# Another order of the steps on all four compute engines of a two-stream, two-model kernel

## What was changed

Only the table `ORDER` is changed: the steps of all four engines are the same ones in another sequence. Among others, TensorE takes slot 1's first transpose (`1turn_x`) after two projections of slot 0 instead of four; VectorE takes slot 1's first normalisation after one `sumsq` of slot 0 instead of two, and its `unit`, `cos` and `sumsq` steps stand in other pairs; GpSimd's `sin` and `split_...` steps are woven in another way. The beginnings of the old and new sequences (GpSimd's whole):

```diff
--- before.py
+++ after.py
 ORDER = {
     "PE": """
-        0turn_x 0qk011 0qk000 0qk010 0qk001 1turn_x 0v00 1qk010 1qk001 1qk000 0v01 0turn_qk001 1v00 0fw_q 1fw_q
-        0turn_qk000 0turn_qk010 0turn_qk011 0sim000 0sim010 1v01 1turn_qk001 1turn_qk000 0sim001 0turn_p000 1qk011
-        0sim011 0pv000 1turn_qk010 1sim000 0turn_p001 0turn_p011 0turn_p010 1sim001 0pv010 0pv011 0pv001 1turn_qk011
-        0turn_o001 1turn_p000 0turn_o000 1sim010 0turn_o010 0turn_o011 0wo00 1turn_p001 1sim011 1pv001 1pv000 0fw_turn
-        0wo01 1turn_o000 0turn_h00 1turn_p010 1turn_p011 1turn_o001 0turn_h01 1pv010 1pv011 1fw_turn 1turn_o010 1wo00
...
+        0turn_x 0qk001 0qk000 1turn_x 0qk010 0qk011 0v00 1qk000 1qk010 0fw_q 1fw_q 0v01 1v00 1qk001 0turn_qk001 1v01
+        0turn_qk000 1qk011 0sim000 1turn_qk000 0turn_qk011 0turn_qk010 0sim001 0sim011 0sim010 1turn_qk001 0turn_p011
+        0turn_p001 1sim000 0turn_p000 1sim001 0pv011 0pv000 0turn_p010 1turn_qk011 0pv001 0pv010 1turn_qk010 0turn_o011
+        0turn_o001 0turn_o000 1sim011 0wo00 1sim010 0turn_o010 1turn_p001 0wo01 0fw_turn 0turn_h00 1turn_p011
+        1turn_p000 0turn_h01 0fw_up 1turn_p010 1pv001 0turn_hn0 1turn_o001 1pv010 1pv000 0gate_hi02 0gate02 1pv011
...
     "DVE": """
-        0moments01 0normed0 0hT_high 0sumsq011 1moments01 0sumsq010 1normed0 0sumsq001 1hT_high 0cos000 0sumsq000
-        0unit001 0unit010 0cos001 0cos010 0unit011 1sumsq001 1sumsq000 0cos011 1cos000 1sumsq010 1unit001 0unit000
-        0max000 1cos001 0fw_norm 1unit010 0max001 1cos010 0max011 0max010 1sumsq011 1unit000 1unit011 1max000 1cos011
-        0mean001 0mean000 0mean011 1max001 0mean010 0fw_unit 1max010 0h2_high00 1max011 1mean000 1mean001 0h2_high01
-        0moments10 0moments11 1mean010 0normed1 1mean011 1h2_high00 0hn_lo0 0fw_act 1moments10 0product02 0product00
-        1h2_high01 0product01 0x_high 0x_lo 0res 1moments11 0sumsq101 1normed1 0unit101 0cos101 1hn_lo0 1fw_act
-        0sumsq100 1product02 1product00 1product01 0sumsq111 0cos100 1x_high 1x_lo 0unit111 1res 0sumsq110 0cos111
-        0unit110 1sumsq101 0cos110 1sumsq100 1cos100 0unit100 0max100 1unit101 1cos101 0max101 0max111 1sumsq110
-        0max110 1sumsq111 1unit110 1unit111 1cos110 1cos111 0mean101 0mean110 0mean100 0mean111 1unit100 1max100
-        1max101 1max111 0h2_high10 1max110 0h2_high11 0moments20 0moments21 0normed2 0hn_lo1 1mean111 1mean101
-        0product12 0product10 0product11 1mean100 1mean110 0moments31 1h2_high10 0normed3 1moments20 1h2_high11 0x1b
-        1moments21 0y_lo 1normed2 0values 0compress 0route 1hn_lo1 0combine 0top0 1product12 1product10 1product11
-        0top1 0top2 1moments31 1x1b 0acc 1normed3 0add0 0top3 0top4 0top5 1compress 1values 1y_lo 1route 0top6 0add1
-        0top7 0top8 1combine 0add2 1top0 1top1 1top2 1acc 0mix0 1add0 1top3 0mix1 1add1 1top4 1top5 1top6 1top7 1top8
-        0att 0add3 1add2 1mix0 0add4 1mix1 0add5 1att 1add3 1add4 0add6 1add5 1add6 0add7 1add7""",
+        0moments01 0normed0 0hT_high 1moments01 0sumsq001 1normed0 0unit001 0cos000 0cos001 0sumsq000 1hT_high
+        0sumsq011 0sumsq010 1sumsq000 0unit011 1cos000 1sumsq010 0fw_norm 0unit010 0cos011 1sumsq001 0cos010 0unit000
+        1unit001 0max000 1cos001 0max001 0max011 1sumsq011 1unit000 1unit011 0max010 1cos011 1unit010 1cos010 0mean000
+        0mean011 0mean001 1max000 1max001 0mean010 1max011 0h2_high00 0fw_unit 1max010 0h2_high01 0moments10 0moments11
+        0normed1 1mean001 0hn_lo0 1mean010 0fw_act 0product02 1mean011 1mean000 0product00 0product01 0x_high 0x_lo
+        0res 0sumsq110 0sumsq100 1h2_high00 0unit110 1moments10 1h2_high01 1moments11 0cos110 1normed1 0sumsq101
+        0cos100 1hn_lo0 0unit101 1fw_act 0cos101 1product02 0sumsq111 1product00 1product01 0unit100 1x_high 0unit111
+        1res 1x_lo 0max101 0cos111 0max100 1sumsq101 1sumsq111 1sumsq100 1unit101 0max110 1cos101 0max111 0mean100
+        1unit111 1cos111 0mean101 1sumsq110 1cos100 1unit110 1cos110 0mean111 0mean110 0h2_high10 1unit100 1max100
+        1max101 0moments20 1max111 1max110 0h2_high11 0moments21 0normed2 1mean101 1mean100 0hn_lo1 1mean111 1mean110
+        0product12 0product10 0product11 1h2_high10 1moments20 0moments31 1h2_high11 0normed3 1moments21 0x1b 1normed2
+        0values 0route 1hn_lo1 0compress 0y_lo 1product12 1product10 1product11 0combine 0top0 1moments31 0top1
+        1normed3 0acc 0top2 0top3 0add0 1values 1x1b 1route 1compress 1combine 1y_lo 0add1 0top4 0top5 1top0 0top6
+        0top7 1acc 0top8 0add2 1top1 1top2 1add0 0mix0 0mix1 1add1 1top3 1top4 1top5 1top6 1top7 0att 0add3 1add2 1top8
+        0add4 1mix0 1mix1 0add5 1att 1add3 0add6 1add4 1add5 1add6 0add7 1add7""",
     "Activation": """
-        0root0 0hT_low 0xT 0squares011 0squares010 0raw_q0 1root0 0squares001 0squares000 0inv_norm011 1hT_low
-        0inv_norm001 0v_out00 1xT 0inv_norm000 0inv_norm010 1raw_q0 1squares001 0v_out01 1squares000 0qkT001
-        1inv_norm001 1squares010 1v_out00 0qkT000 1fw_sq 0fw_sq 0qkT010 0qkT011 1v_out01 0exp000 1inv_norm010
-        1inv_norm000 0fw_root 0pT000 1squares011 1qkT000 1qkT001 0exp001 0exp011 0exp010 1inv_norm011 0pT011 0pT010
-        0pT001 1exp000 1qkT010 1qkT011 0oT000 0oT001 1exp001 1pT001 1pT000 0oT010 0oT011 0h2_low00 1exp010 0fw_qT
...
+        0root0 0xT 0hT_low 0squares001 1root0 0inv_norm001 0raw_q0 0squares000 0squares011 1hT_low 0squares010 1xT
+        1squares000 0v_out00 0inv_norm011 1squares010 1raw_q0 1fw_sq 1v_out00 0fw_sq 1squares001 1inv_norm000
+        0inv_norm000 0inv_norm010 0v_out01 0qkT001 0qkT000 1v_out01 1squares011 1inv_norm001 1qkT000 0qkT011
+        1inv_norm010 0qkT010 0exp000 0exp001 0exp011 1inv_norm011 1qkT001 0pT001 0pT011 0fw_root 0pT000 0exp010 0pT010
+        1qkT011 1qkT010 0oT001 0oT000 1exp001 0oT011 1exp000 0h2_low00 0oT010 1exp011 0h2_low01 0fw_qT 1exp010 1pT011
...
     "Pool": """
-        0sin001 0sin000 0sin010 0sin011 1sin000 0split_gate11 1sin001 0split_gate10 1sin010 1sin011 0split_gate01
-        0split_qkv1 0split_qkv2 0split_qkv0 0split_gate00 0split_up0 0split_up7 0split_up3 0sin101 0split_up4 0sin100
-        0sin111 0split_up5 0split_up6 0sin110 1sin100 1sin101 0split_up1 0split_up2 0load_w 1sin110 1sin111 0causal0
-        0causal1 0sparse1 1causal0 0sparse0 1causal1 1sparse0 1sparse1""",
+        0sin001 0sin000 0sin011 1sin000 0split_gate00 0sin010 0split_qkv2 1sin001 0split_gate11 1sin011 1sin010
+        0split_qkv1 0split_gate01 0split_gate10 0split_qkv0 0split_up5 0split_up0 0split_up1 0split_up2 0split_up3
+        0split_up4 0sin100 0sin110 0sin101 0split_up7 0split_up6 0sin111 1sin101 1sin100 0load_w 1sin111 1sin110
+        1causal1 1causal0 0causal1 0causal0 0sparse0 0sparse1 1sparse0 1sparse1""",
 }
```

More of the change, by code:

```diff
@@ L55 @@
[L55 to L68, removed]
-    "DVE": """
-        0moments01 0normed0 0hT_high 0sumsq011 1moments01 0sumsq010 1normed0 0sumsq001 1hT_high 0cos000 0sumsq000
-        0unit001 0unit010 0cos001 0cos010 0unit011 1sumsq001 1sumsq000 0cos011 1cos000 1sumsq010 1unit001 0unit000
-        0max000 1cos001 0fw_norm 1unit010 0max001 1cos010 0max011 0max010 1sumsq011 1unit000 1unit011 1max000 1cos011
-        0mean001 0mean000 0mean011 1max001 0mean010 0fw_unit 1max010 0h2_high00 1max011 1mean000 1mean001 0h2_high01
-        0moments10 0moments11 1mean010 0normed1 1mean011 1h2_high00 0hn_lo0 0fw_act 1moments10 0product02 0product00
-        1h2_high01 0product01 0x_high 0x_lo 0res 1moments11 0sumsq101 1normed1 0unit101 0cos101 1hn_lo0 1fw_act
-        0sumsq100 1product02 1product00 1product01 0sumsq111 0cos100 1x_high 1x_lo 0unit111 1res 0sumsq110 0cos111
-        0unit110 1sumsq101 0cos110 1sumsq100 1cos100 0unit100 0max100 1unit101 1cos101 0max101 0max111 1sumsq110
-        0max110 1sumsq111 1unit110 1unit111 1cos110 1cos111 0mean101 0mean110 0mean100 0mean111 1unit100 1max100
-        1max101 1max111 0h2_high10 1max110 0h2_high11 0moments20 0moments21 0normed2 0hn_lo1 1mean111 1mean101
-        0product12 0product10 0product11 1mean100 1mean110 0moments31 1h2_high10 0normed3 1moments20 1h2_high11 0x1b
-        1moments21 0y_lo 1normed2 0values 0compress 0route 1hn_lo1 0combine 0top0 1product12 1product10 1product11
-        0top1 0top2 1moments31 1x1b 0acc 1normed3 0add0 0top3 0top4 0top5 1compress 1values 1y_lo 1route 0top6 0add1
-        0top7 0top8 1combine 0add2 1top0 1top1 1top2 1acc 0mix0 1add0 1top3 0mix1 1add1 1top4 1top5 1top6 1top7 1top8
-        0att 0add3 1add2 1mix0 0add4 1mix1 0add5 1att 1add3 1add4 0add6 1add5 1add6 0add7 1add7""",
@@ L85 @@
-    "Activation": """
-        0root0 0hT_low 0xT 0squares011 0squares010 0raw_q0 1root0 0squares001 0squares000 0inv_norm011 1hT_low
-        0inv_norm001 0v_out00 1xT 0inv_norm000 0inv_norm010 1raw_q0 1squares001 0v_out01 1squares000 0qkT001
-        1inv_norm001 1squares010 1v_out00 0qkT000 1fw_sq 0fw_sq 0qkT010 0qkT011 1v_out01 0exp000 1inv_norm010
```

(33 more changed lines are left out.)

## The computation

```python
def reference(x, ...):
    xn = _layernorm(x)
    x = x + _L0_attn_ref(xn, ...) + _L0_ffn_ref(xn, ...)
    xn = _layernorm(x)
    return x + _L1_attn_ref(xn, ...) + _L1_ffn_ref(xn, ...)

def _layer(x, ...):                    # two of these in _L0_ffn_ref
    q, k, v = split(shift_token(x) @ wqkv)            # 8 heads of 64
    q, k = rotary_xpos(l2norm(q) * qs, l2norm(k) * ksc)   # t*cos + rotate_half(t)*sin
    x = x + local_attention(q, k, v) @ wo             # window of 64
    h = layernorm(shift_token(x)) @ w1 + b1
    a, g = split(h)
    return x + (a * gelu(g)) @ w2 + b2

def _L0_attn_ref(x, ...):              # 256 tokens are one chunk: only the first weights are used
    q = l2_normalize(heads(rms_norm(x @ wq.T)))
    return W1 @ (silu(W0 @ q) * (W2 @ q))
```

## The kernel as it stood

| | before |
|---|---|
| time, median of 3 runs | 228.21 us (227.25 to 234.08) |
| profiled execution's own time | 228.44 us |
| its span, slowest core (core 6) | 226.6 us |
| spans of the eight cores | 221.7 to 226.6 us |
| TensorE busy | 208.3 us (92%) |
| VectorE busy | 172.0 us (76%) |
| ScalarE busy | 128.0 us (56%) |
| GpSimd busy | 59.3 us (26%) |
| mean granted clock of TensorE, core 6 | 0.845 |
| chain that ended last | TensorE 57%, VectorE 30%, issue 6%, ScalarE 2% |

### Its profile

The page is one execution under the profiler, slowest core; times in us unless marked ns, Lnnn a source line. Parts: engine busy times, 40 slices in busy tenths (PEclk is TensorE's granted clock), DMA queues, the critical chain, the costliest instruction groups (busy, mean ns, idle before and its releaser), DMA issues.

```text
span 226.6 us, 4482 instructions; the slowest of 8 cores (221.7 to 226.6 us)
## 1 busy us (share of the span) xinstructions
PE 208.3 (92%) x1540; PEld 174.7 (77%) x1540; DVE 172.0 (76%) x532; ACT 128.0 (56%) x331; POOL 59.3 (26%) x66
## 2 busy tenths in 40 slices
PE   3869997999996998997999999979999999999994
PEld 3623856688794876886788888858999999998994
DVE  2299998397979679899889757689789799965322
ACT  2265545476653676773871776547646584747260
POOL 0636471109215005274534000001000630080000
PEclk9986886588888888886788888886889999999999
DMA  6999941000640000011127000000000000000001
GB/s 142 306 294 333 345 140 24 0 3 0 208 166 0 3 1 0 19 32 24 25 81 292 3 0 1 3 0 0 3 0 1 3 0 1 4 0 3 0 0 49
DMA packets 5541, 14.22 MB, mean 63 GB/s; under 512 B 477, under 2 KB 3343, under 8 KB 5135
## 3 DMA queue, kind: packets, MB, share of 16 engines
q1 hardware_dynamic: 4655, 7.66, 11.0%
q0 software_dynamic: 576, 5.68, 7.2%
q10 hardware_dynamic: 288, 0.59, 1.3%
HBM read 12.60 MB, written 0.26 MB: 57 GB/s over the span
## 4 chain that ended last, share of the span: by engine, by line
PE 57%; DVE 30%; issue 6%; ACT 2%; DMA 1%; POOL 1%; DVEq 0%; POOLq 0%; ACTq 0%
PE ps L958 46%; PE ps L961 6%; PE ps L965 6%; DVE bufC L649 4%; DVE bufB L649 3%; DVE qk_n L759 3%; DVE ssq L670 2%; DVE bufB L654 2%; DVE newt L649 2%; DMA ident<-in_ident 1%; DVE newt L668 1%; DVE top L654 1%; DVE fast L894 1%; DVE ssq L787 1%; DVE qk_n L760 1%
## 5 line engine op out<-in xcount | busy, mean ns | idle before, releaser
L401 POOL TENSOR_TENSOR bufA<-bufB,tab_sin 128x512 f32<-128x512 f32 x16 | 22.6, 1420 | 54.4 <-DVE bufB L649 50.7
L602 ACT ACTIVATE qkT<-ps,small 128x256 f32<-128x256 f32 x64 | 25.4, 477 | 12.7 <-PE ps L958 12.6
L958 PE MATMUL ps<-m_w,qkT 128*128 128x128 f32 x256 | 31.7, 281 | 0.1
L958 PEld LDWEIGHTS ps<-m_w,qkT 128*128 128x128 f32 x256 | 30.2, 196 | 0.7 <-DVE fast L894 0.5
L958 PEld LDWEIGHTS ps<-qkT 64*64 64x64 f32 (+1 forms) x192 | 17.8, 178 | 7.0 <-issue 6.6
L958 PE MATMUL ps<-qkT 64*64 64x128 f32 (+1 forms) x192 | 21.8, 317 | 0.0
L958 PE MATMUL ps<-x_hi,m_w_hi 128*128 128x256 f32 x64 | 20.6, 322 | 0.0
L961 PE MATMUL ps<-ident,bufB 128*128 128x128 f32 x104 | 18.2, 311 | 0.9 <-DVE bufB L649 0.4
L958 PE MATMUL ps<-x_hi,m_w_lo 128*128 128x256 f32 x64 | 18.2, 284 | 0.0
L958 PE MATMUL ps<-x_lo,m_w_hi 128*128 128x256 f32 x64 | 18.2, 284 | 0.0
L894 DVE SCALAR_TENSOR_TENSOR fast<-ps,comb,fast 128x128 f32<-128x128 f32 x32 | 9.5, 344 | 10.6 <-PE ps L958 10.4
(11 more groups left out here) (202 smaller groups left out, 499.7 us busy)
## 6 DMA issues: line engine op xcount, KB each, us to landing
m_w_hi<-in_m_w POOLq DMA_DIRECT2D x1, 2048.0 KB, 17.5
m_w<-in_m_w SPq DMA_DIRECT2D x1, 2048.0 KB, 9.4
m_w<-in_m_w POOLq DMA_DIRECT2D x1, 2048.0 KB, 9.1
vmix<-v SPq DMA_DIRECT2D x8, 130.0 KB, 2.3
wqkv<-in_wqkv SPq DMA_DIRECT2D x3, 256.0 KB, 7.0
m_w<-in_wqkv SPq DMA_DIRECT2D x1, 768.0 KB, 22.0
wqkv_hi<-in_wqkv POOLq DMA_DIRECT2D x1, 768.0 KB, 11.8
m_w<-in_w SPq DMA_DIRECT2D x1, 684.0 KB, 13.2
```

The lines of the kernel that those rows point to most:

```text
L401: nc.gpsimd.tensor_tensor(bufA[:, j, hs].rearrange("p h (a n) -> p h a n", a=2), halves[:, :, ::-1], tab, ALU.mult).then_inc(done["sin"], 1)
L602: last = nc.scalar.activation(hbuf[:, s, e % 2, 2 * t + i, :], ps[s][:, 1 - t, S * i:S * (i + 1)], ACT.Relu, bias=m_b1[:, e, 2 * t + i:2 * ...
L958: return nc.tensor.matmul(out, a, b, start=start, stop=stop, skip_group_check=shared)
```

## Forecast, written ahead of the run

VectorE was taken to set the pace up to 35 us, TensorE to lead later. From 228.2 us, 3.1 us of early stalls were taken off and later stalls counted nothing: 225.1 us, range 220.5 to 229.5 us.

## Timing with the edit

The edit saved 6.9% of the run time.

The changed kernel took 213.19 us (median of 10 runs, 210.24 to 235.82), the kernel before 228.13 us (10 runs). The ratio is 0.931, with an interval of 0.926 to 0.937: 14.9 us or about 7% faster, where 225.1 us was forecast and a change within 2% was held likeliest. The profiled execution took 213.34 us, with a span of 211.4 us on its slowest core (core 7).

The account below looks back on a forecast made before the run.

Parts of the forecast that it names:

- A VectorE instruction with its operands in SBUF waits for a GpSimd instruction that reads SBUF, a reduction does not: VectorE under GpSimd's sine products: SBUF-only instructions stand still, e.g. 1.13 us instead of 0.18; PSUM ones or reductions go on.
- Three stalls stand on the chain ahead of 35 us, they go, and 3.1 us are gained there: VectorE's chain steps of 1.15, 1.77 and 1.14 us lose 1.0, 1.1 and 1.0 us, all taken as gained.
- The later stalls, around 56 to 119 us, count nothing: Similar stalls around 56, 70, 100 and 119 us lie where TensorE has the other stream's work; nothing net counted.
- Denser work of TensorE meets a clock of 0.7 to 0.8: Reason for counting no net gain from the later stalls: denser TensorE work can meet a clock of 0.7 to 0.8.
- Delayed sine products on four turns cost 5.1 us: Strongest opposite case: four path turns each wait 1.27 us, no stalls gone, 233.3 us; slower by over 2% given 0.06.

## Review

### Why the prediction was wrong

The forecast was 225.1 us, 3.1 us under the kernel before; the kernel took 213.19 us, 14.9 us under it. The direction was right and the size was not. The gain hangs on a cause that the forecast did not have, TensorE's clock level: with the level alone brought back, 14.8 of the 14.9 us were gone. The stalls that are worth most once the level is away the forecast had set at nothing.

**Main cause: the first steps keep TensorE off a lower clock level.** In the profile before, the granted clock of all eight cores fell between 12 and 15 us to 0.81 of full speed and stayed there, apart from dips to 0.50, until about 172 us. Before that fall TensorE had run four projections in a row, 3.67 us on core 0. In the new order it runs two (1.95 us), waits until it can transpose the second input, and runs the others behind it, and no core of its profiled execution went to 0.81. Over all its executions 12 of 112 cores did, against 84 of 120 in the kernel before, and the five executions with such cores took 227.8 to 235.8 us, as long as the kernel before or longer. The strongest evidence is the new order with two projections computed once more in that wait: 227.98 us, as long as the kernel before, with 22 of 32 cores on the level. With only the first steps changed, none of 32 cores was on it and the kernel took 221.75 us instead of 228.09; with only the later steps changed it took 225.35 us. Leaving the level is not enough by itself: with the smallest such move in the old order, two of the four projections put behind the second input's transpose, none of 32 cores was on it either, and yet the kernel took 226.49 us.

**Second cause: VectorE stands still less.** Off the level, the old later order gave core spans of 216.3 us and the new one 207.2 us. VectorE's busy time fell from 172.1 to 161.6 us. In the old later order the stalls stand on the chain of work that ended last (with only the first steps new, core 7, start us and us; a step of this kind takes 0.15 to 0.17 us when nothing holds it):

```profile
97.08 1.16 DVE newt L664
98.26 1.21 DVE newt L645
...
103.82 1.17 DVE newt L664
```

Two more, of 1.15 and 1.76 us, stand there at 115.60 and 117.98 us; by an estimate from these durations the five lose 5.1 us. In the kernel after, the same stretch of the chain, from 89 to 143 us, has one such piece:

```profile
102.47 1.00 DVE bufC L649
```

TensorE waited 8.0 us for table products over the old later order, 4.1 us of it in this stretch, and not at all over the new one. With GpSimd's sine products and weight splits replaced by fills with zeros, which read nothing (those parts of the result left out), the old later order came down to 199.1 us and the new one to 203.4 us: the new order is not better in itself, it is better because it meets fewer overlaps. A fill is also shorter than what it replaces, and the clock was a little higher (median 1.000 against 0.980), so not all of the 17 us that the old later order won there need be stalls; TensorE had waited at most 0.5 us in its matmuls and 0.7 us in its weight loads for the sine products.

**Step by step.**

- *A VectorE instruction with its operands in SBUF waits for a GpSimd instruction that reads SBUF, a reduction does not: right.* Without GpSimd's reads the table product's mean went from 888 to 689 ns, and in the kernel before none of the products that read PSUM and none of the 32 reductions of 128x512 took over 692 ns. The Trainium skill (SBUF — State Buffer, section Who interferes with whom) has the same rule: two SBUF inputs contend with GpSimd's reads, a write alone does not, and a reduction never contends; the traces agree: with only the first steps new, a reduction that began at 91.49 us, under a sine product that ran from 91.38 us for 1.29 us, took its usual 0.67 us (core 0).
- *Three stalls stand on the chain ahead of 35 us, they go, and 3.1 us are gained there: not borne out.* The three come to 3.0 us unrounded, and the chain of the kernel before has more of them:

```profile
25.74 0.82 DVE qk_n L760
...
27.88 1.76 DVE bufC L649
...
33.10 0.83 DVE q_factor L767
```

The new chain still has a table product of 2.08 us at 16.25 us and a small step of 1.24 us at 34.49 us. Cores off the level had 215.2 us in the kernel before and 216.3 us with the new first steps, so up to about 20 us nothing was won. Two steps of VectorE on core 0 show where the gain of the later order came. In the kernel with only the first steps new, the second input's first layer is through at 88.41 us and its normalisation in the second layer begins at 143.43 us:

```profile
88.41 0.49 DVE L817 TENSOR_SCALAR x_hi<-ps,small 64x256 fp32r<-64x256 f32 x1
...
143.43 0.54 DVE L806 TENSOR_SCALAR hnT<-ps,small 128x256 f32<-128x256 f32 x1
```

In the kernel after the same two steps:

```profile
89.67 0.49 DVE L821 TENSOR_SCALAR x_hi<-ps,small 64x256 fp32r<-64x256 f32 x1
...
139.02 0.54 DVE L810 TENSOR_SCALAR hnT<-ps,small 128x256 f32<-128x256 f32 x1
```

It is 1.3 us behind at the first and 4.4 us ahead at the second, and 4.0 us ahead at the end (209.4 against 213.4 us): for the second input, which ends last, the new order wins its time on this core between 89 and 143 us, in the second layer. The first input gets its lead earlier: it is 4.9 us ahead at the end of its first layer (69.90 against 74.78 us) and 5.4 us at the normalisation in the second (123.96 against 129.35 us). How much of that lead comes from ahead of 35 us was not separated.
- *The later stalls, around 56 to 119 us, count nothing: the term that was left at zero.* The later order as a whole measured 9.1 us off the level. These stalls did not all lie behind TensorE's work for the other stream. Four of them stood on the chain of the kernel before (core 6):

```profile
99.57 1.16 DVE newt L668
100.75 1.21 DVE newt L649
...
119.02 1.14 DVE ssq L670
...
121.38 1.78 DVE bufC L649
```

On the level the new later order is worth little all the same: 223.9 us of a core with the old order, 222.1 us with the new later one. The likely reason is that at 0.81 TensorE's own work is longer and hides more of VectorE's: TensorE waited 3.3 to 4.9 us for table products in the kernel before and 6.0 to 8.1 us at nearly full clock with only the first steps new.
- *Denser work of TensorE meets a clock of 0.7 to 0.8: the step that failed.* It took the clock of the profile before as a property of the work, and counted no gain from it. It was a level entered once, early: without it the mean clock was 0.975 on the slowest core instead of 0.845. Between its dips the clock of the profile before is 0.81 in every window from 20 to 168 us, whether TensorE was dense or thin; that was there to be read.
- *Delayed sine products on four turns cost 5.1 us: not seen.* The kernel took 213.19 us, and in the kernel after TensorE waited for sine products 0.7 us or less on any core.

A core's median span was 223.9 us before on the level and 207.2 us after off it, 16.7 us less. Clock first and order second, these are 7.6 us (223.9 to 216.3) and 9.1 us; order first, 1.8 us (223.9 to 222.1) and 14.9 us. The shares depend on the path, because each makes the other worth more.

What stays open: why the level was entered in only 12 of 112 cores of the kernel after, though its TensorE is later just as dense on eight cores at once; why it is left near 172 us while TensorE is fully busy; and why the smallest move gave back what it had won.

### What to carry to other kernels

Read the granted clock in narrow windows before costing a change: where it sits on a value like the 0.81 here through dense and thin stretches alike, it may be a level with an entry, and what the engine did in the few microseconds before the entry is the place to experiment. A test that costs one run is to add or take away matmuls in an idle stretch right there and to leave the order alone. Price the stalls of the second engine at the clock that the change will bring, not at the one of the profile: a faster TensorE lays them bare.

### What the runs showed of the hardware

- The 0.81 level came and went by pairs of neighbouring cores (0 and 1, 2 and 3, and so on), also within one group of four: the kernel with the repeated projections had cores 0, 1, 4 and 5 at 0.85 and cores 2, 3, 6 and 7 at 0.98 or more. The Trainium skill (TensorE: Matmul & The Clock Gate, Part 1: The HAM clock gate) has it for a whole die and for as long as the load lasts; here the measurement decides. In the kernel before, TensorE of core 0 was busy without a gap from 170 to 176 us while its clock rose from 0.81 to 1.00. In twelve pairs with four projections in a row, the nine in which both cores ran them in 3.67 to 3.73 us entered the level, and the three in which at least one core took 4.00 us or more did not.
- Eight cores at once stayed at or near the full clock through 200 us of nearly continuous matmuls: in the profiled execution of the kernel after TensorE was busy 189.0 of 211.4 us on the slowest core, and the mean clocks were 0.975 to 1.0.
- The granted clock of the windows can miss a slow stretch at the start. Core 7 of the kernel after ran its first two projections in 3.58 us, where core 0 took 1.95 us, and both have 1.00 in the clock's column there:

```profile
9.83 3.58 PE L958 MATMUL ps<-wqkv,hT 128*128 128x512 f32 x4 [1.23 <-ACT hT L473]
```

The records of these matmuls have a median of 592 ns on core 0 and of 1061 ns on core 7. The duration of one and the same matmul shows such a stretch where the clock's column does not.
